# Separate loads and scales for the first head pair's weights, whole-head rows per stack request, and mask rows sent earlier, in a two-layer attention kernel

## What was changed

The weights of the first pair (192 columns of each matrix) get their own DMA requests, ahead of the rotary tables, and their own scales; the maxima, scales and splits of the other seven pairs come later, in the middle of the ropes on VectorE, after the sixth high part on ScalarE, and after all eight low parts on GpSimd. The rounded weights are stored so that a head's 64 rows come out on adjacent partitions, so each stack operand takes one request of 64 rows where it took two of 32; this stores 256 columns of a pair where 192 were stored. The mask rows of chunks 0 and 1 are sent ahead of the second head's stacks, the first score products stand after max pieces 12, 16 and 20 (before: 21, 22 and 23), and the value-weight products move from among the max pieces to among the ropes. A copy of the transposed input to SBUF is left out.

```diff
-HALF_STACKED, HALF_STACKED_LOW = 128, 64
+HALF_STACKED, HALF_STACKED_LOW = 64, 32
...
-MODEL_AFTER = (2, 5)
+MODEL_AFTER = (13, 15)
+REST_MAX_AFTER, REST_TURN_AFTER, REST_SPREAD_AFTER = (3, 5), 8, 9
...
-SCORES_AFTER = AHEAD * PER_SLOT - 5
+SCORES_AFTER = (12, 16, 20)
...
+        def raw_rows(w, a, b, swapped):
+
+            return w[:, a * WB:b * WB].rearrange("p (r h c) -> p r h c", h=2, c=WB // 2)\
+                [:, :, :, swapped * (HD // 2):swapped * (HD // 2) + HD]
+
+        def rounded_rows(w, a, b, swapped):
+
+            return w[:, a * 2 * P:b * 2 * P].rearrange("p (r s h c) -> p r s h c", s=2, h=2, c=HD)[:, :, swapped, :, :]
...
-            sp.dma_start(WQ[:, :], wqT).then_inc(w_in[0], 16)
+            sp.dma_start(first_block(WQ), first_block(wqT)).then_inc(w_in[0], 16)
             for half in range(2):
-                sp.dma_start(WKU[half * L:half * L + L, :], wkT).then_inc(w_in[1], 16)
+                sp.dma_start(first_block(WKU)[half * L:half * L + L, :], first_block(wkT)).then_inc(w_in[0], 16)
             for half in range(2):
                 cs = slice(half * 2 * CH, (half + 1) * 2 * CH)
                 sp.dma_start(COS[:, cs], cosT[:, cs]).then_inc(t_in[half], 16)
                 sp.dma_start(SIN[:, cs], sinT[:, cs]).then_inc(t_in[half], 16)
+            sp.dma_start(WQ[:, WB:], wqT[:, WB:]).then_inc(w_in[1], 16)
+            for half in range(2):
+                sp.dma_start(WKU[half * L:half * L + L, WB:], wkT[:, WB:]).then_inc(w_in[2], 16)
...
-                for at, of in STACKS[slot]:
-                    sp.dma_start(QS[at:at + HD // 2, slot, cs], SG[of:of + HD // 2, 0, cs]).then_inc(stacked[slot][half], 16)
-                    for low in range(2):
-                        sp.dma_start(KK[HD * low + at:HD * low + at + HD // 2, slot, cs], SG[of:of + HD // 2, 2, cs])\
-                            .then_inc(stacked[slot][half], 16)
+                rows_ = slice(HD * slot, HD * slot + HD)
+                sp.dma_start(QS[0:HD, slot, cs], SG[rows_, 0, cs]).then_inc(stacked[slot][half], 16)
+                for low in range(2):
+                    sp.dma_start(KK[HD * low:HD * low + HD, slot, cs], SG[rows_, 2, cs]).then_inc(stacked[slot][half], 16)
                 sp.wait_ge(low_ready, n)
-                for at, of in STACKS[slot]:
-                    sp.dma_start(QS[HD + at:HD + at + HD // 2, slot, cs], SG[of:of + HD // 2, 1, cs])\
-                        .then_inc(stacked[slot][half], 16)
-                for at, of in STACKS[slot]:
-                    sp.dma_start(QM[at:at + HD // 2, slot, cs], SG[of:of + HD // 2, 0, cs]).then_inc(stacked_low[slot][half], 16)
-                    sp.dma_start(KL[at:at + HD // 2, slot, cs], SG[of:of + HD // 2, 3, cs]).then_inc(stacked_low[slot][half], 16)
+                sp.dma_start(QS[HD:P, slot, cs], SG[rows_, 1, cs]).then_inc(stacked[slot][half], 16)
+                sp.dma_start(QM[0:HD, slot, cs], SG[rows_, 0, cs]).then_inc(stacked_low[slot][half], 16)
+                sp.dma_start(KL[0:HD, slot, cs], SG[rows_, 3, cs]).then_inc(stacked_low[slot][half], 16)
...
-            def first_keys(half, ready):
-
-                cs = slice(half * 2 * CH, (half + 1) * 2 * CH)
-                for at, of in STACKS[0]:
-                    for low in range(2):
-                        sp.dma_start(KK[HD * low + at:HD * low + at + HD // 2, 0, cs], SG[of:of + HD // 2, 2, cs])\
-                            .then_inc(ready, 16)
+            def first_keys(cs, ready):
+
+                for low in range(2):
+                    sp.dma_start(KK[HD * low:HD * low + HD, 0, cs], SG[0:HD, 2, cs]).then_inc(ready, 16)
 
             sp.wait_ge(high_ready, NCH)
+            sp.dma_start(QS[0:HD, 0, :], SG[0:HD, 0, :]).then_inc(first_stack, 16)
             sp.wait_ge(low_ready, NCH)
-            for at, of in STACKS[0]:
-                for low in range(2):
-                    sp.dma_start(QS[HD * low + at:HD * low + at + HD // 2, 0, :], SG[of:of + HD // 2, low, :])\
-                        .then_inc(first_stack, 16)
-            for at, of in STACKS[0]:
-                sp.dma_start(QM[at:at + HD // 2, 0, :], SG[of:of + HD // 2, 0, :]).then_inc(first_low, 16)
-            sp.wait_ge(high_ready, NCH + 2)
-            first_keys(0, first_stack)
+            sp.dma_start(QS[HD:P, 0, :], SG[0:HD, 1, :]).then_inc(first_stack, 16)
+            for c in range(2):
+                sp.wait_ge(high_ready, NCH + c + 1)
+                first_keys(slice(c * CH, (c + 1) * CH), first_quarter[c])
+            sp.dma_start(QM[0:HD, 0, :], SG[0:HD, 0, :]).then_inc(first_low, 16)
             sp.wait_ge(high_ready, 2 * NCH)
-            first_keys(1, second_half)
+            first_keys(slice(2 * CH, S), second_half)
+            mrow(0, 0)
             sp.wait_ge(low_ready, 2 * NCH)
-            for at, of in STACKS[0]:
-                sp.dma_start(KL[at:at + HD // 2, 0, :], SG[of:of + HD // 2, 3, :]).then_inc(first_low, 16)
+            sp.dma_start(KL[0:HD, 0, :], SG[0:HD, 3, :]).then_inc(first_low, 16)
             stack(0, 1, 0)
+            mrow(0, 1)
             stack(0, 1, 1)
-            mrow(0, 0)
-            mrow(0, 1)
             mrow(0, 2)
...
+            def turn_maxima(k, columns, n):
+
+                pe.wait_ge(am_ready, k + 1)
+                if k:
+                    pe.wait_ge(iv_ready, k)
+                pe.transpose(OU[0:n, 0:P], columns, mat(IDENT)).then_inc(am_turned, 1)
+
+            def spread_maxima(k, n):
+
+                pe.wait_ge(dg_ready, k + 1)
+                pe.matmul(OU[:, P:P + n], ONES[0:n, :], DG[0:n, k, 0:n], start=True, stop=True,
+                          skip_group_check=True).then_inc(am_spread, 1)
+
             pe.wait_ge(m_in, 16)
             for c in range(NCH):
                 pe.wait_ge(xn_ready, 4 * c + 4)
                 tile_T(lambda t: XN[:, t, :], c, xnt_ready, B4[c])
-
-            pe.wait_ge(am_ready, 1)
-            pe.transpose(OU[0:3, 0:P], AM[:, 0:3], mat(IDENT)).then_inc(am_turned, 1)
-            pe.wait_ge(dg_ready, 1)
-            pe.matmul(OU[:, P:P + 3], ONES[0:3, :], DG[0:3, 0, 0:3], start=True, stop=True,
-                      skip_group_check=True).then_inc(am_spread, 1)
+                if c == 1:
+                    turn_maxima(0, AM[:, 0:3], 3)
+                if c == 2:
+                    spread_maxima(0, 3)
...
-                pe.wait_ge(lats_used, half + 1)
+                pe.wait_ge(zt_copied, half + 2)
...
+                    if a == REST_TURN_AFTER:
+                        turn_maxima(1, AM[:, 6:8], 2)
+                    if a == REST_SPREAD_AFTER:
+                        spread_maxima(1, 2)
                     if a in ZT_AFTER:
                         ffn_transposes(ZT_AFTER.index(a))
                     if a == 2 * ROPES - 5:
                         latent_by_token()
+                    if a in MODEL_AFTER:
+                        latent_to_model(MODEL_AFTER.index(a))
                 elif kind == "max":
                     if a == 0:
-                        pe.wait_ge(first_stack, 128)
+                        pe.wait_ge(first_stack, 32)
+                        pe.wait_ge(first_quarter[0], 32)
+                    if PIECES[a][0] == 4 and PIECES[a][1] == 0:
+                        pe.wait_ge(first_quarter[1], 32)
                     if PIECES[a][0] == 8 and PIECES[a][1] == 0:
-                        pe.wait_ge(second_half, 64)
+                        pe.wait_ge(second_half, 32)
                     max_piece(a, n, 0)
-                    if a in MODEL_AFTER:
-                        latent_to_model(MODEL_AFTER.index(a))
-                    if a == SCORES_AFTER:
+                    if a == SCORES_AFTER[0]:
                         pe.wait_ge(gg_copied, 2)
                         pe.wait_ge(zt_copied, NCH)
                         pe.wait_ge(lats_used, 2)
                         pe.sem_inc(unit_summed, PBUF)
-                        pe.wait_ge(first_low, 64)
+                        pe.wait_ge(first_low, 32)
                         pe.wait_ge(kl_ready, 1)
-                    if SCORES_AFTER <= a < SCORES_AFTER + LAG:
-                        g = a - SCORES_AFTER
+                    if a in SCORES_AFTER:
...
-                v.tensor_tensor(XL[:, cs], XNT[:, cs], XH[:, cs], ALU.subtract).then_inc(split_ready, 1)
-
+                v.tensor_tensor(XL[:, cs], B4[c], XH[:, cs], ALU.subtract).then_inc(split_ready, 1)
+
+            v.wait_ge(w_in[0], 48)
+            v.tensor_reduce(AM[:, 0:1], first_block(WQ), AX.X, ALU.max, apply_absolute_value=True)
+            v.tensor_reduce(AM[:, 2:3], first_block(WKU), AX.X, ALU.max, apply_absolute_value=True).then_inc(am_ready, 1)
             split(0)
-            v.wait_ge(w_in[0], 16)
-            v.tensor_reduce(AM[:, 0:1], WQ[:, :], AX.X, ALU.max, apply_absolute_value=True)
-            v.wait_ge(w_in[1], 32)
```

(168 more changed lines are left out.)

## What the kernel has to compute

```python
def reference(x, wq, w_kv_down, w_k_up, w_v_up, wo, ffn_weight, ...):     # x: 1 x 2048 x 128, 16 heads of 64
    xn = layernorm(x)
    q = rope(split_heads(xn @ wq.T))
    latent = xn @ w_kv_down.T                       # 64 wide
    k, v = rope(split_heads(latent @ w_k_up.T)), split_heads(latent @ w_v_up.T)
    p = softmax(causal(q @ k.T / sqrt(64)))         # per head, 2048 x 2048
    x = x + merge_heads(p @ v) @ wo.T + quantised_ffn(xn, ffn_weight)
    return second_layer(x)                          # small attention and a coupling network
```

## Where the time went without the edit

| what | value |
|---|---|
| median of 3 runs | 813.42 us (811.85 to 813.79) |
| the profiled execution's own time, its span | 815.12 us, 813.3 us |
| TensorE busy, over the span | 763.0 us (94%) |
| TensorE busy between 80 and 770 us | 681.22 of 690 us, granted clock 1.00 |
| TensorE busy, granted clock, 40 to 60 us | 12.76 of 20 us, 0.61 |
| TensorE busy, granted clock, 60 to 80 us | 16.14 of 20 us, 0.71 |
| SyncE, issuing one stack request | 0.59 us each, one after the other |
| VectorE maximum over a 1536-column weight | 1.75 us each, two of them |

### One profiled run, no edit

How to read it: one execution, slowest core, us unless ns; L and a number is a source line. 1 busy time by engine, 2 the same in 40 slices (tenths; PEclk the granted TensorE clock), 3 DMA queues, 4 the chain that set the end, 5 groups by cost and what they waited for, 6 DMA issues and landing times.

```text
span 813.3 us, 24674 instructions
## 1 busy us (share of the span) xinstructions
PE 763.0 (94%) x9955; PEld 506.5 (62%) x9955; DVE 661.7 (81%) x1611; ACT 490.9 (60%) x853; POOL 650.8 (80%) x713
## 2 busy tenths in 40 slices
PE   2868999999999999999999999999999999999678
PEld 1324666766676666666776667666766667677335
DVE  6866898888989898888878897889788987783674
ACT  6734667566656666566656666666656665666533
POOL 1735999889988989899978999899979898999000
PEclk9957999999999999999999999999999999999879
DMA  9340011111022011301111102201130112000233
GB/s 264 91 107 24 3 42 41 38 42 31 13 52 68 2 41 42 79 3 41 41 43 38 34 16 52 62 9 34 41 80 2 41 41 70 13 2 2 53 77 78
DMA packets 28354, 37.72 MB, mean 46 GB/s; under 512 B 8400, under 2 KB 13648, under 8 KB 28240
## 3 DMA queue, kind: packets, MB, share of 16 engines
q1 hardware_dynamic: 28240, 36.14, 17.6%
HBM read 6.69 MB, written 1.05 MB: 10 GB/s over the span
## 4 chain that ended last, share of the span: by engine, by line
PE 71%; DVE 17%; issue 4%; ACT 3%; SPq 3%; DMA 2%; POOL 0%; ACTq 0%; DVEq 0%
PE ST L593 12%; PE ST L594 12%; PE WK L571 11%; PE OO L613 7%; PE OO L611 7%; PE OO L615 7%; DVE MP L1023 5%; DVE WK L1072 2%; DVE WK L1019 2%; DVE XN L1075 1%; PE ST L597 1%; DMA PR<-wkT 1%; DVE XN L1080 1%; PE WK L559 1%; PE WK L561 1%
## 5 line engine op out<-in xcount | busy, mean ns | idle before, releaser
L1457 POOL TENSOR_TENSOR PL<-PR 128x512 f16<-128x512 f32 (+3 forms) x640 | 565.2, 914 | 79.2 <-ACT PR L1294 75.6
L1294 ACT ACTIVATE PR<-ST,SC 128x512 f32<-128x512 f32 (+3 forms) x640 | 378.6, 620 | 207.6 <-PE ST L594 125.5
L1023 DVE TENSOR_REDUCE MP<-WK 128x1 f32<-128x512 f32 x384 | 259.9, 685 | 68.4 <-PE WK L571 66.7
L611 PE MATMUL OO<-LS,PR 128*128 128x65 f16 x2176 | 230.8, 192 | 0.5 <-POOL PL L1457 0.2
L613 PE MATMUL OO<-LS,PR 128*128 128x64 f16 x2176 | 230.3, 193 | 0.0
L615 PE MATMUL OO<-LS,PL 128*128 128x65 f16 x2176 | 229.7, 192 | 0.0
L571 PE MATMUL WK<-KK,QS 128*128 128x512 f16 (+3 forms) x640 | 224.1, 354 | 4.9 <-DMA KK<-SG 4.2
L593 PE MATMUL ST<-QS,KK 128*128 128x512 f16 (+3 forms) x640 | 223.1, 349 | 5.7 <-DMA QM<-MT 3.5
L594 PE MATMUL ST<-QM,KL 65*128 65x512 f16 (+3 forms) x640 | 224.4, 351 | 0.0
L611 PEld LDWEIGHTS OO<-LS,PR 128*128 128x128 bf16 x2176 | 201.7, 97 | 27.9 <-POOL PL L1457 0.9
L613 PEld LDWEIGHTS OO<-LS,PR 128*128 128x128 bf16 x2176 | 200.1, 97 | 23.1
(11 more groups left out here) (246 smaller groups left out, 841.2 us busy)
## 6 DMA issues: line engine op xcount, KB each, us to landing
KK<-SG SPq DMA_DIRECT2D x128, 64.0 KB, 2.0
QS<-SG SPq DMA_DIRECT2D x120, 64.0 KB, 2.0
QM<-SG SPq DMA_DIRECT2D x60, 64.0 KB, 2.0
KL<-SG SPq DMA_DIRECT2D x60, 64.0 KB, 2.0
SG<-COS SPq DMA_DIRECT2D x16, 128.0 KB, 2.3
X<-x SPq DMA_DIRECT2D x4, 256.0 KB, 4.0
COS<-cosT SPq DMA_DIRECT2D x2, 512.0 KB, 11.1
SIN<-sinT SPq DMA_DIRECT2D x2, 512.0 KB, 14.4
```

Of the source, the lines that this page charges most:

```text
L611: pe.matmul(o, PH[:, b, j, ts], LS[:, k0 + j, 0:L + 1], start=(k0 + j + t == 0), stop=False, skip_group_check=True)
L1023: v.tensor_reduce(best, WK[:, bank_of(n), 0:w], AX.X, ALU.max).then_inc(piece_done, 1)
L1294: act.activation(PR[:, g % PBUF, j, n0:CH], ST[:, scores_bank(g, j), n0:CH], ACT.Exp, scale=SC[:, 0:1]).then_inc(probs_ready, 1)
L1457: pool.tensor_tensor(PL[:, b, j, n0:CH], PR[:, b, j, n0:CH], PH[:, b, j, n0:CH], ALU.subtract)\
```

## Measured

Run time stayed within half a per cent, up by 0.41%.

The changed kernel takes 817.46 us (median of 6 executions, 816.24 to 817.95) against 813.53 us (811.85 to 814.98): the ratio on record is 1.0041, with a 95% interval of 1.0024 to 1.0058 (the two medians divided give 1.0048). It is slower, by 3.9 us between the medians and by 2.0 to 4.7 us within the interval.

A forecast was written before the change was run, and what follows sets the result against it. TensorE, busy 681.22 of 690 us in the main loop, was taken as the bound, with the prologue's order setting the pace before it: 813.4 - 3.9 = 809.5 us, range 803.0 to 813.0 us; faster 0.76, within 0.3% 0.16, slower 0.08.

The forecast's parts named there:

- The main loop is left as it is, and what the prologue gains or loses reaches the end.: Main loop, 80 to 770 us: TensorE busy 681.22 of 690 us, unchanged; the difference arises before and arrives whole.
- The first rope starts about 5 us earlier, the sixth high part near 39 us.: Prologue: a small first load starts the first rope earlier; the sixth high part comes only 1 to 2 us earlier.
- The mask row no longer holds the first scores.: Prologue: with the mask row ahead of the stacks, first scores, at 66.26 us before, no longer wait for the queue.
- A new wait takes its place: ScalarE's last high parts end near 48 us, GpSimd's low parts near 49 us, the two weight splits behind them take 14.7 us, and the first exp starts near 64 us.: Prologue, ScalarE and GpSimd: the first exp waits for the weight splits, near 64 us against some 67.5 us before.
- The max pieces behind it are paced as before, so 3.5 to 4 us reach the main loop.: Between first exp and main loop: max pieces keep their pace, so some 3.5 to 4 us are gained, giving 809.5 us.
- The prediction's way to a slower end: GpSimd: strided weight splits half as long again, 7.3 us more, first exp about 71 us, about 817 us; slower 0.08.

## Review

### Why the prediction was wrong

The prediction put the change at 809.5 us, 4 us faster; it measured 817.46 us, 3.9 us slower. The main cause is the order of TensorE's work around the first exp: with one constant put back, which sets where the first three score units stand, the same kernel took 812.77 us, as long as the kernel before (813.24 us beside it). (A score unit is the two score products of one slot; its exp follows on ScalarE.) The prediction's steps, one by one:

- *The main loop is left as it is, and what the prologue gains or loses reaches the end.* Right for the main loop: 675.06 us before and 674.96 us after lie between the first and last normalisation, and 675.05 to 675.28 us in four further kernels. That it reaches the end whole is not borne out: the work behind the last normalisation took 59.0 to 61.9 us in the six profiles.
- *The first rope starts about 5 us earlier, the sixth high part near 39 us.* Right: TensorE's first rope went from 21.90 to 15.96 us, the sixth high part from 40.53 to 39.12 us.
- *The mask row no longer holds the first scores.* Right: the first score product went from 66.26 to 53.02 us, in part because the change had also moved it forward; put back behind the later piece it started at 56.09 us.
- *A new wait takes its place: ScalarE's last high parts end near 48 us, GpSimd's low parts near 49 us, the two weight splits behind them take 14.7 us, and the first exp starts near 64 us.* Right: 47.8, 49.0, 14.9 and 63.96 us. The first exp came 3.5 us earlier than before (67.50 us).
- *The max pieces behind it are paced as before, so 3.5 to 4 us reach the main loop.* This step failed. The change had also moved the first three score units from max pieces 21, 22 and 23 to pieces 12, 16 and 20. The second unit waits for the first exp, and TensorE works in order, so nine of the 26 pieces stood behind that wait where three had stood before. TensorE idled for 7.97 us, VectorE for 8.51 us, and only then did the nine pieces run. From the first exp to the first rope of the main loop it took 9.16 us where it had been 5.35 us: 3.8 us, more than the 3.5 us gained. The granted clock in that time was no lower than before, 0.69 of full speed against 0.62.

The time from the first exp to the first rope of the main loop depends on the number of pieces behind the second score unit, 4.2 to 6.3 us with three and 8.8 to 9.2 us with nine; among the kernels with three the shortest had a granted clock of 1.00 in that time and the longest 0.50. The first exp is released by GpSimd's splits in the changed kernel and its three variants, and by the first scores in the other two.

| kernel | pieces behind | first exp | to the first rope of the main loop | granted clock in that time | time |
|---|---|---|---|---|---|
| before | 3 | 67.50 | 5.35 | 0.62 | 813.53 |
| changed | 9 | 63.96 | 9.16 | 0.69 | 817.46 |
| changed, score units back behind pieces 21 to 23 | 3 | 63.51 | 6.28 | 0.50 | 812.77 |
| changed, the first weight split ahead of the last two low parts | 9 | 59.42 | 8.83 | 0.72 | 809.45 |
| changed, both | 3 | 60.52 | 5.70 | 0.70 | 807.26 |
| before, with the mask rows sent early alone | 3 | 60.97 | 4.23 | 1.00 | 807.89 |

So two orders meet at the first exp: GpSimd's splits of the other pairs' weights, placed in one row behind all low parts, hold the first exp until 63.96 us, and the score units, moved forward, keep nine max pieces behind that wait. Putting back the one constant takes 4.7 us away and leaves a kernel that can't be told from the one before (ratio 0.9985 to 1.0004); moving the first split forward takes 8.0 us away; both take 10.2 us. That only the time of the first exp counts is refuted by the first of these, where it moved by 0.45 us. The constant explains 4.7 of the 8.0 us between the predicted and the measured time; the other 3.3 us stay open. With the constant back the first exp came 4.0 us earlier than before and the time did not fall: in its profile TensorE ran at half clock to the first rope, 2.5 us were left at the first normalisation, and the work behind the last normalisation took 61.9 us where it had taken 60.3 us; why it did is not known.

The prediction's way to a slower end had nearly the measured time (817 us) and another mechanism: strided splits on GpSimd half as long again. They took 14.9 us where the sum had 14.7 us: a strided subtraction, 3.72 us for 1792 columns, cost as much a column as the plain one before, 2.74 us for 1344.

What the change was worth without this: mask rows sent early, put alone into the kernel before, gave 807.89 us, and the whole change with both orders changed 807.26 us; the executions overlap (806.51 to 809.65 and 806.23 to 807.43), so no gain of the separate loads, scales and wider requests beyond the mask rows is shown. That the mask rows alone are worth all of 5.3 us is not shown either: in that profile 2.8 us of the lead arose before they are sent.

Also open: the moved split gained 8.0 us where its first exp and first rope came 4.5 and 4.9 us earlier. The profiled executions put 0.7 us more before the first normalisation and 1.5 us behind the last one, where the granted clock is 0.89 in the one and 0.91 in the other; which of it is the change's doing was not tried. Of the 3.9 us between the medians the two profiled executions show 1.1; the mechanism is theirs, and the rest, 2.8 us, is known from the times alone.

### What to carry to other kernels

When an instruction is moved forward because its own wait has gone, look at what else it waits for, and at what stands behind it in its engine's in-order queue: a score unit moved ahead of nine independent pieces put them behind an exp that was not due for 8 us. Work that had not held back the first exp where it stood (GpSimd's weight splits, at 23 and at 37 us before) should be placed by the deadline of what needs it, not behind everything else of its kind. The Trainium skill, in Perfetto Trace Analysis, section Optimization Strategy, says to look at the gaps of the limiting engine and at the semaphore that each waits for; the trace agrees: the gap of 7.97 us and its releaser, the first exp, lead to the splits. What the gap costs is then read from what stands behind it in the queue: nine pieces where there had been three.

### What the runs showed of the hardware

A stack request of 64 rows (128 KB) took SyncE as long to issue as one of 32 rows (64 KB): 0.59 us each, in the timelines of SyncE after and before.

```profile
50.30 0.59 SPq L397 DMA_DIRECT2D QS<-SG  x1
```

```profile
49.22 0.59 SPq L383 DMA_DIRECT2D QS<-SG  x1
```

On GpSimd a scale with one tensor input over 1344 columns took 3.68 us, longer than a subtraction with two over as many, 2.74 us; VectorE's maximum over one tensor of 1344 columns took 1.55 us. The Trainium skill, in GPSIMD Engine Reference, section 4.1 Engine selection, has two-input operations about half as fast as on VectorE and one-input ones roughly at line rate; the first roughly agrees with this case (512 columns: 1.16 us against 0.69 us), the second does not for this scale, and the measurement decides.

The key weights, loaded by the same instructions, landed at 16.4 us in the profile of the kernel before and at 14.7 us in that of the kernel before with only the mask rows moved, and at the last of ScalarE's eight high parts, still ahead of the moved rows, the difference was 2.8 us. Differences of this size between two single profiles cannot by themselves be put down to a change.
